# A routed FFN on one core: 256-row blocks of one expert in place of pairs of 128-row blocks, and weight splits moved

## The diff under test

A block is now 256 rows of one expert, and one step of the loop takes one block. A group of s tiles needs at most s + 7 such blocks instead of (2 s + 8) / 2 pairs, so the loop has 99 steps in place of 84, each with the same rows. In `hidden` one weight load now serves 256 columns: 12 matmuls with 256 columns in place of 24 with 128. In `output` the 24 matmuls stay (the hidden rows are the weights there) in another order, and one bias matmul replaces two. A step reads one expert number into a register in place of two, through another call, which leaves out the run-time check of its bounds.

W1 is split after the convolution of quads 2 and 3, no longer of quads 0 and 1, and `rank(0)` also comes after it. W2 is no longer split through PE: GpSimd scales it, ACT rounds the high half, and GpSimd subtracts, all ahead of the first scatter in GpSimd's order. Row loads and result stores take two blocks, or one at the end of a group with an odd count. The tables are set anew.

```diff
-NS = [2 * s + E for s in GS]
-S0 = [sum(NS[:g]) for g in range(G + 1)]
-P0 = [s // 2 for s in S0]
+NB = [s + E - 1 for s in GS]
+P0 = [sum(NB[:g]) for g in range(G + 1)]
 NP = P0[G]
...
-START = {6: 2, 7: 5, 8: 8, 9: 11, 10: 15, 11: 19, 12: 23, 13: 27, 14: 32, 15: 37}
-STATS = {2: 0, 3: 9, 4: 27}
-ROUTE = {1: 0, 2: 17, 3: 33, 4: 43}
-COMBINE = {0: 24, 1: 26, 2: 60, 3: 62, 4: 64, 5: 66, 6: 78, 7: 80, 8: 82, 9: 83}
+START = {6: 3, 7: 7, 8: 11, 9: 15, 10: 20, 11: 25, 12: 30, 13: 35, 14: 41, 15: 46}
+STATS = {2: 0, 3: 13, 4: 35}
+ROUTE = {1: 0, 2: 21, 3: 41, 4: 52}
+COMBINE = {0: 34, 1: 36, 2: 64, 3: 66, 4: 68, 5: 70, 6: 92, 7: 94, 8: 96, 9: 98}
...
+            pool.wait_ge(w2_in, 16)
+            for c in range(E):
+                w = slice(c * HID, (c + 1) * HID)
+                nc.gpsimd.tensor_scalar(YG[1][:, w], YG[1][:, w], W2S, 1.0, ALU.mult, ALU.mult).then_inc(w2_scaled, 1)
+            for c in range(E):
+                w = slice(c * HID, (c + 1) * HID)
+                pool.wait_ge(w2hi_made, c + 1)
+                nc.gpsimd.tensor_tensor(W2L[:, w], YG[1][:, w], W2H[:, w], ALU.subtract).then_inc(w2lo_made, 1)
 
             def scatter(g):
...
             for n in (2, 3):
                 plus_norm(n)
-            split_weights(E)
+            for c in range(E):
+                w2_high(c)
+            split_weights()
...
-            def expert(b):
-                return pe.value_load(BEI[0:1, b:b + 1], min_val=0, max_val=(E - 1) * P)
-
-            def hidden(p, es):
+            def expert(p):
+                return nc.values_load(BEI[0:1, p:p + 1], engines=(mybir.EngineType.PE,), min_val=0, max_val=(E - 1) * P,
+                                      skip_runtime_bounds_check_because="the count of ends at or under a block is at most seven")
+
+            def hidden(p, e):
                 pe.wait_ge(xT_made, p + 1)
                 at = p % 2 * 2 * BW
+                hi, lo = XT[:, at:at + BW], XT[:, at + BW:at + 2 * BW]
                 for h in range(2):
                     if p:
                         pe.wait_ge((loa_made, lob_made)[h], p)
-                    for t in range(2):
-                        hi, lo = XT[:, at + t * P:at + (t + 1) * P], XT[:, at + BW + t * P:at + BW + (t + 1) * P]
-                        for c in (2 * h, 2 * h + 1):
-                            o = PH[h][:, c % 2 * BW + t * P:c % 2 * BW + (t + 1) * P]
-                            wh = W1H[:, bass.ds(es[t] * C + c * P, P)]
-                            wl = W1L[:, bass.ds(es[t] * C + c * P, P)]
-                            nc.tensor.matmul(o, wh, hi, start=True, stop=False)
-                            nc.tensor.matmul(o, wh, lo, start=False, stop=False)
-                            last = nc.tensor.matmul(o, wl, hi, start=False, stop=True)
+                    for c in (2 * h, 2 * h + 1):
+                        o = PH[h][:, c % 2 * BW:(c % 2 + 1) * BW]
+                        wh = W1H[:, bass.ds(e * C + c * P, P)]
+                        wl = W1L[:, bass.ds(e * C + c * P, P)]
+                        nc.tensor.matmul(o, wh, hi, start=True, stop=False)
+                        nc.tensor.matmul(o, wh, lo, start=False, stop=False)
+                        last = nc.tensor.matmul(o, wl, hi, start=False, stop=True)
                     last.then_inc((ha_done, hb_done)[h], 1)
 
-            def output(p, es):
+            def output(p, e):
                 pe.wait_ge(loa_made, p + 1)
                 pe.wait_ge(lob_made, p + 1)
                 if p >= 2:
                     pe.wait_ge(y_made, p - 1)
-                for t in range(2):
-                    py = PY[p % 2][:, t * P:(t + 1) * P]
-                    nc.tensor.matmul(py, KH[:, H_B2M:H_B2M + P], B2[:, bass.ds(es[t], P)], start=True, stop=False)
-                    for c in range(C):
+                py = PY[p % 2]
+                nc.tensor.matmul(py[:, 0:BW], KH[:, H_B2M:H_B2M + P], B2[:, bass.ds(e, P)].unsqueeze(1).to_broadcast([P, 2, P]),
+                                 start=True, stop=False, skip_group_check=True)
+                for c in range(C):
+                    wh = W2H[:, bass.ds(e * C + c * P, P)]
+                    wl = W2L[:, bass.ds(e * C + c * P, P)]
+                    for t in range(2):
                         at = (p % 2 * C + c) * BW + t * P
-                        wh = W2H[:, bass.ds(es[t] * C + c * P, P)]
-                        wl = W2L[:, bass.ds(es[t] * C + c * P, P)]
-                        nc.tensor.matmul(py, HH[:, at:at + P], wh, start=False, stop=False)
-                        nc.tensor.matmul(py, HL[:, at:at + P], wh, start=False, stop=False)
-                        last = nc.tensor.matmul(py, HH[:, at:at + P], wl, start=False, stop=c == C - 1)
+                        o = py[:, t * P:(t + 1) * P]
+                        nc.tensor.matmul(o, HH[:, at:at + P], wh, start=False, stop=False, skip_group_check=True)
+                        nc.tensor.matmul(o, HL[:, at:at + P], wh, start=False, stop=False, skip_group_check=True)
+                    for t in range(2):
+                        at = (p % 2 * C + c) * BW + t * P
+                        o = py[:, t * P:(t + 1) * P]
+                        last = nc.tensor.matmul(o, HH[:, at:at + P], wl, start=False, stop=c == C - 1, skip_group_check=True)
                 last.then_inc(y_done, 1)
...
             for n in (0, 1):
                 convolve(n)
-            pe.wait_ge(w1_in, 16)
-            pe.wait_ge(b1_in, 16)
-            pe.wait_ge(kh_in, 16)
-            split_weights(0)
             for n in (0, 1):
                 xn_transpose(n)
             for n in (0, 1):
                 score(n)
-            rank(0)
             for n in (2, 3):
                 pe.wait_ge(score_made, n - 1)
                 h0_transpose(n)
...
             for n in (2, 3):
                 convolve(n)
-            pe.wait_ge(w2_in, 16)
-            split_weights(E)
+            pe.wait_ge(kh_in, 16)
+            rank(0)
+            pe.wait_ge(w1_in, 16)
+            pe.wait_ge(b1_in, 16)
+            split_weights()
```

More of the change, by code:

```diff
@@ L25 @@
 Q0 = [t // GT for t in T0]
-NS = [2 * s + E for s in GS]
-S0 = [sum(NS[:g]) for g in range(G + 1)]
-P0 = [s // 2 for s in S0]
+NB = [s + E - 1 for s in GS]
+P0 = [sum(NB[:g]) for g in range(G + 1)]
 NP = P0[G]
-NC = NP // 2
-TM, NSM = max(GS), max(NS)
+TM, NBM = max(GS), max(NB)
 BW = 2 * P
 CW = 2 * BW
+CH = [(g, p, min(2, P0[g + 1] - p)) for g in range(G) for p in range(P0[g], P0[g + 1], 2)]
+C0 = [[c[0] for c in CH].index(g) for g in range(G)] + [len(CH)]
+CB = [next(i for i, c in enumerate(CH) if c[1] <= p < c[1] + c[2]) for p in range(NP)]
 XR, YR = 4, 3
@@ L74, in sem @@
             return ctx.enter_context(nc.semaphore(name))
-        rows = [nc.dram_tensor(f"rows{b}", [P * NSM, P], F32, kind="Internal").ap() for b in range(2)]
-        yrows = [nc.dram_tensor(f"yrows{g}", [P * NS[g], P], F32, kind="Internal").ap() for g in range(G)]
-        rows_p = [rows[g % 2][0:P * NS[g], :].rearrange("(p b) d -> p (b d)", p=P) for g in range(G)]
+        rows = [nc.dram_tensor(f"rows{b}", [BW * (NBM + 1), P], F32, kind="Internal").ap() for b in range(2)]
+        yrows = [nc.dram_tensor(f"yrows{g}", [BW * NB[g], P], F32, kind="Internal").ap() for g in range(G)]
+        rows_p = [rows[g % 2][0:BW * NB[g], :].rearrange("(p b) d -> p (b d)", p=P) for g in range(G)]
         yrows_p = [r.rearrange("(p b) d -> p (b d)", p=P) for r in yrows]
@@ L120, in build @@
         IDX = sb("IDX", [P, 2 * TILES], I32)
-        BEF = sb("BEF", [1, NSM * (E - 1)])
-        BES = sb("BES", [1, NSM])
-        BEI = sb("BEI", [1, S0[G]], I32)
+        BEF = sb("BEF", [1, NBM * (E - 1)])
+        BES = sb("BES", [1, NBM])
+        BEI = sb("BEI", [1, NP], I32)
         IDLE = sb("IDLE", [P, 1])
@@ L129, in build @@
         HL = sb("HL", [P, 2 * C * BW], F16)
-        B1R = XHL[:, :].bitcast(F32)
+        B1R = X[:, TILES * P - E * HID:TILES * P]
         B2F, BT = HL[:, :].bitcast(F32), HH[:, 0:E * P]
-        ZW = NSM * P // 4
+        ZW = 2 * (NBM + 1) * P // 4
         ZERO = XB[:, 0:ZW]
@@ L155, in build @@
         w_done, whi_made, w_rest, wlo_made = sem("w_done"), sem("whi_made"), sem("w_rest"), sem("wlo_made")
+        w2_scaled, w2hi_made, w2lo_made = sem("w2_scaled"), sem("w2hi_made"), sem("w2lo_made")
         b2_zero, bt_made, b2_made = sem("b2_zero"), sem("bt_made"), sem("b2_made")
@@ L189, in chunk_cols @@
         def chunk_cols(ch):
-            g = group_of(2 * ch, P0)
-            at = (2 * ch - P0[g]) * BW
-            return g, slice(at, at + CW)
+            g, p, n = CH[ch]
+            return g, slice((p - P0[g]) * BW, (p - P0[g] + n) * BW), n * BW
         @block.sync
@@ L206, in load_rows @@
             def load_rows(ch):
-                g, c = chunk_cols(ch)
-                if 2 * ch == P0[g]:
+                g, c, w = chunk_cols(ch)
+                if ch == C0[g]:
                     sp.wait_ge(scattered[g], 2 * GS[g] * 16)
```

(94 more changed lines are left out.)

21 lines of the change are left out of this document (8 added, 13 removed).

## The program it belongs to

```python
# conv: h = LN(LN(x)); x1 = x + LN(x) + relu((adj @ h) @ W_rel + b_rel + h @ W_root)
def _L0_ffn_ref(x, Wg, bg, W1, b1, W2, b2):          # x here is LN(x1); the output is x1 + this
    gate_scores = jnp.einsum('bsd,ed->bse', x, Wg) + bg
    topk_scores, topk_idx = jax.lax.top_k(gate_scores, K)      # K = 2 of E = 8
    topk_probs = jax.nn.softmax(topk_scores, axis=-1)
    combine = ...                                    # probabilities at the two chosen experts
    for e in range(E):
        h = jax.nn.relu(jnp.einsum('bsd,hd->bsh', x, W1[e]) + b1[e])   # 128 -> 512
        y = jnp.einsum('bsh,dh->bsd', h, W2[e]) + b2[e]                # 512 -> 128
        out = out + combine[..., e:e + 1] * y
```

## Where the time went without the edit

| what | value |
|---|---|
| time, median of 3 runs | 927.74 us (927.34 to 937.48) |
| profiled execution: time, span | 933.23 us, 931.4 us |
| mean granted TensorE clock | 0.775 of full |
| PE matmul busy | 534.5 us (57%), 5,260 matmuls |
| PE weight loads busy | 421.6 us (45%) |
| DVE / ACT / POOL busy | 308.0 / 286.0 / 249.0 us |
| scatter on POOL (L280) | 128 x 968 ns |
| gather on POOL (L293) | 128 x 946 ns |
| chain that ended last | PE 49%, "issue" 23%, another core or an unknown queue 11%, ACT 7%, DVE 7% |

### One profiled run, no edit

One profiled execution on the slowest core, in us unless ns is written; L12 is line 12 of the kernel. 1 busy time (PEld: TensorE's weight loads), 2 busy tenths in 40 slices (PEclk: granted clock), 3 DMA queues, 4 the chain that ended last, 5 costly groups with the idle time before them and its releaser, 6 DMA issues.

```text
span 931.4 us, 16664 instructions
## 1 busy us (share of the span) xinstructions
PE 534.5 (57%) x5260; PEld 421.6 (45%) x5260; DVE 308.0 (33%) x1063; ACT 286.0 (31%) x586; POOL 249.0 (27%) x263
## 2 busy tenths in 40 slices
PE   5986652388657319887410087667328777615740
PEld 4365551277656308766210076446116666404630
DVE  7381560145417104656200043312002442101461
ACT  3454220165345106554200044223013333203310
POOL 1033017400420750000677400410740000471023
PEclk9777675599879658998755589869659999857985
DMA  8702001111211111221111111111211121111131
GB/s 330 320 20 77 18 31 52 48 53 47 60 44 52 49 42 52 65 63 39 51 65 51 34 36 46 52 63 50 54 45 56 46 74 68 52 51 34 47 106 54
DMA packets 33873, 60.52 MB, mean 65 GB/s; under 512 B 14595, under 2 KB 14851, under 8 KB 33157
## 3 DMA queue, kind: packets, MB, share of 16 engines
q1 hardware_dynamic: 19558, 31.65, 10.1%
q0 software_dynamic: 8192, 16.79, 6.1%
q10 hardware_dynamic: 6048, 11.01, 3.1%
HBM read 30.60 MB, written 28.84 MB: 64 GB/s over the span
## 4 chain that ended last, share of the span: by engine, by line
PE 49%; issue 23%; another core or an unknown queue 11%; ACT 7%; DVE 7%; POOL 1%; DMA 1%; ACTq 0%; DVEq 0%; SPq 0%; POOLq 0%
PE PH L904 10%; PE PY L921 6%; PE PH L906 5%; PE PH L905 5%; PE PY L923 4%; PE PY L922 4%; ACT XT L704 3%; PE PY L916 2%; PE PX L886 2%; PE PB L817 2%; POOL YG L293 1%; DVE HL L511 1%; PE PA L825 1%; PE PA L826 1%
## 5 line engine op out<-in xcount | busy, mean ns | idle before, releaser
L904 PE MATMUL PH<-XT,W1H 128*128 128x128 f16 x672 | 162.2, 243 | 145.2 <-ACT XT L704 51.0
L280 POOL DMA_INDIRECT rows<-XHL,IDX x128 | 124.0, 968 | 355.4 <-DVE IDX L492 317.9
L511 DVE SCALAR_TENSOR_TENSOR HL<-PH,HH 128x512 f16<-128x512 f32 x168 | 113.9, 689 | 314.4 <-ACT HH L711 294.6
L293 POOL DMA_INDIRECT YG<-yrows,IDX x128 | 121.1, 946 | 315.2 <-DMA yrows<-YB 277.2
L905 PE MATMUL PH<-XT,W1H 128*128 128x128 f16 x672 | 158.5, 238 | 34.9 <-issue 34.9
L906 PE MATMUL PH<-XT,W1L 128*128 128x128 f16 x672 | 158.3, 237 | 32.6 <-issue 32.6
L711 ACT ACTIVATE HH<-PH 128x512 f16<-128x512 f32 x168 | 99.5, 597 | 191.5 <-PE PH L906 133.6
L922 PE MATMUL PY<-W2H,HL 128*128 x672 | 146.8, 227 | 19.7 <-issue 19.7
L921 PE MATMUL PY<-W2H,HH 128*128 x672 | 146.8, 227 | 17.6 <-issue 17.4
L904 PEld LDWEIGHTS PH<-XT,W1H 128*128 x672 | 69.5, 103 | 191.0 <-issue 165.7
L923 PE MATMUL PY<-W2L,HH 128*128 x672 | 146.0, 226 | 14.1 <-issue 14.1
(11 more groups left out here) (185 smaller groups left out, 604.6 us busy)
## 6 DMA issues: line engine op xcount, KB each, us to landing
XB<-rows SPq DMA_DIRECT2D x42, 256.0 KB, 2.7
yrows<-YB ACTq DMA_DIRECT2D x42, 256.0 KB, 2.0
rows<-XB SPq DMA_DIRECT2D x2, 2560.0 KB, 14.6
YG<-in_w SPq DMA_DIRECT2D x2, 2048.0 KB, 11.6
out<-X SPq DMA_DIRECT2D x16, 256.0 KB
X<-in_x SPq DMA_DIRECT2D x3, 1024.0 KB, 12.4
ADJ<-in_adj SPq DMA_DIRECT2D x32, 64.0 KB, 2.8
rows<-XHL,IDX POOLq DMA_INDIRECT x128
```

The source lines that it names most:

```text
L280: nc.gpsimd.indirect_dma_start(rows[g % 2], bass.IndirectOffsetOnAxis(ap=IDX[:, col:col + 1], axis=0), XHL[:, src:src + 2 * P].bitcast(F32 ...
L293: nc.gpsimd.indirect_dma_start(YG[g % 2][:, dst:dst + P], None, yrows[g], bass.IndirectOffsetOnAxis(ap=IDX[:, col:col + 1], axis=0)).then_ ...
L511: nc.vector.scalar_tensor_tensor(HL[:, at:at + 2 * BW], PH[h][:, :], 0.0, HH[:, at:at + 2 * BW], ALU.max, ALU.subtract).then_inc((loa_made ...
L904: nc.tensor.matmul(o, wh, hi, start=True, stop=False)
```

## Expected

The prediction took the kernel as bound by GpSimd's indirect DMAs, during which PE nearly stands still, and otherwise by PE's own steps. From 928 us it took 17 us for the loop and 9 us for the opening: 902 us, between 866 and 948.

## Measured

The edit saved 9.5% of the run time.

| | before | after |
|---|---|---|
| time, median of 10 runs | 930.74 us | 843.38 us (835.85 to 845.4) |
| ratio | | 0.9051, 95% interval 0.9009 to 0.9094 |
| profiled execution: time, span | 933.23 us, 931.4 us | 844.72 us, 842.6 us |
| mean granted TensorE clock | 0.775 | 0.740 |
| matmuls in the record | 5,260 | 4,759 |

What follows compares the result with a forecast made beforehand.

Steps and rivals of the forecast that it cites:

- The cost of a step: PE's undisturbed loop: 4.8 us a step (hidden layer 1.6, gap 0.75, output 2.0), against 5.86 us a pair before.
- the distances between matmuls: Hidden layer: 24 matmuls some 87 ns apart (2.1 us) become 12 some 130 ns apart (1.6 us).
- The sum over the steps: Whole loop: 99 steps take 475 us where 84 pairs took 492 us, a gain of 17 us.
- The gap: Ahead of the hidden layer: about 1.3 us, mostly two register loads; 0.75 us with one load and no check.
- a rival: Gap isn't register loads, stays 1.3 us: step 5.4 us, 99 steps 43 us more, near 962 us; slower had chance 0.22.
- 18% more steps: Loop: 99 steps in place of 84 pairs, at 4.8 against 5.86 us each, still a gain of 17 us.
- The opening: Before the loop: 9 us saved, as W2's split of about 10 us leaves PE while W1's moves but stays.
- The first scatter: In the opening: it waits for GpSimd's subtraction of W2 and so starts at about the same time.
- The stretches under GpSimd's indirect DMAs: PE all but stands still, 39 matmuls in 50 us; some 280 us of the DMAs inside the loop stay.
- DVE and ACT stayed under PE's time: In the loop: both do 18% more steps but stay under PE's time for one.

## Review

### Why the prediction was wrong: right direction, wrong cost of a step

**The main cause.** What the change gained is the second set of register instructions (PE's loads of an expert number and the arithmetic that makes weight addresses from it). With two experts in a pair, PE's instruction list had 40 register instructions beside 54 matmuls (2 loads of expert numbers, 4 for their checks, 34 for weight addresses); with one expert in a step it has 18 beside 41. PE got through the old list in 5.8 us and through the new one in 3.0 us. Two runs show it from both sides:

| kernel | matmuls, register instructions | step | time |
|---|---|---|---|
| before, 84 pairs | 54, 40 | 5.79 us | 930.74 us |
| before, no checks | 54, 36 | 5.19 us | 892.51 us |
| before, no checks, one expert's register for both blocks | 54, 18 | 3.04 us | 796.32 us |
| after, 99 blocks | 41, 18 | 2.99 us | 843.38 us |
| after, hidden layer in 24 narrow matmuls | 53, 18 | 3.01 us | 852.91 us |
| the same with the output's order of before, the expert number in two registers | 54, 36 | 5.22 us | 964.6 us |

Loading the same number into two registers took the whole gain away and 4% more (964.6 us against 928.42 for the kernel before run beside it). Using one register in the kernel before gave more than the whole change (796.32 us, with a second block's rows sent through the first block's expert). Between the last two rows of the table, 18 register instructions cost 2.21 us a step, some 0.12 us each on average; as a cost of the instruction that is an estimate from below, since with 18 of them the matmuls stand 56 ns apart without a break and hide them. The average covers unlike things: between the second and the third row, one load fewer took 0.67 us from the stretch of transposes and gap (0.90 to 0.23 us), eight addresses fewer took 0.77 us from the hidden layer (2.11 to 1.34 us), and nine fewer took 0.64 us from the output (2.09 to 1.45 us).

**The cost of a step: the direction right, the size wrong.** The prediction took a step for 4.8 us (hidden layer 1.6, output 2.0, gap 0.75); it took 2.98 us (1.31, 1.45, and no gap), so that 99 steps without disturbance come to 295 us in place of the 475 us that it reckoned. The step that failed is the reading of the distances between matmuls. It treated the 87 ns between the hidden matmuls as a cost of the matmuls themselves, to be saved only by making fewer and wider ones, and left the output, with the same 24 matmuls, at 2.0 us. But the timeline before the change held the sign against that, in the middle of the output (start us, us, ...):

```profile
734.91 0.22 PE L921 MATMUL PY<-W2H,HH 128*128 x1
734.96 0.22 PE L922 MATMUL PY<-W2H,HL 128*128 x1
735.02 0.22 PE L923 MATMUL PY<-W2L,HH 128*128 x1
735.13 0.22 PE L921 MATMUL PY<-W2H,HH 128*128 x1
```

Three matmuls stand 50 to 60 ns apart, and the next three, with the next address, start 110 ns later. The array can do one in some 56 ns, fresh weights included; the rest was the instruction list. With 24 narrow hidden matmuls put back into the changed kernel, 24 of them took 1.34 us, against 1.31 us for 12 wide ones, so weights used for 256 columns gained 0.03 us a step.

The Trainium skill, "TensorE: Matmul & The Clock Gate", section "Back-to-back issue gap", gives about 81 ns for a sustained stream of weight loads and 128-column matmuls, and about 56 ns for matmuls by themselves. The traces here differ from it: with a weight load ahead of each, they stand 56 ns apart where the register instructions are few (24 in 1.34 us), and on average 80 to 87 ns where they are many (26 in 2.08 us, 24 in 2.10 us); the measurement decides.

**The sum over the steps: counted as if all were undisturbed.** The prediction multiplied an undisturbed step, one with neither other work nor indirect DMAs beside it, by all steps (84 times 5.86 us against 99 times 4.8 us). That failed too, the other way: with the measured 2.98 us the same sum gives 928 - (492 - 295) = 731 us even without the 9 us for the opening, and the kernel took 843. Where the norm, convolution and scoring of later rows stand between the steps, a step took 4.96 us on average (346.73 to 436.07 us), against 6.26 us for a pair before; what limits it there was not tried. At the start of GpSimd's last scatter of rows 15.5 us were gained (575.67 against 591.22 us), and at the last gather of results 89 us (811.32 against 900.29 us). Behind that scatter the trace has 36 pairs before and 42 steps after, so that undisturbed steps would give 36 x 5.86 - 42 x 2.98 = 86 us, an estimate; 73 us were measured. So the step cost explains the gain where the steps follow each other, and that the forecast came within 60 us owes something to two errors that pull against each other.

**The gap: its owner right in kind, too small in effect.** The prediction put the 1.3 us ahead of the hidden layer down to the two register loads, with a rival by which it was something else and the kernel would end near 962 us. It was the register work: in the kernel before, without checks, the stretch of transposes and gap fell from 1.68 to 0.90 us, and with one register to 0.23 us. The trace before shows it outright: in the gap PE's list has the two loads, 0.30 us each, at 736.90 and 737.55 us, each followed by its check (0.15 and 0.02 us), and gets to the wait ahead of the hidden layer only at 738.34 us. The waits named ACT's row copy for the gap (11.6 us in ten pairs), which had been done by then and was not the cause: the copy itself is the same after the change, and the wait is gone. That not even 0.75 us was left comes from the rest of the step: where PE's instruction list runs ahead of its array, a register load is hidden too. In the changed kernel the load still takes 0.30 us, but it starts at 692.41 us, among the output's matmuls and 0.98 us before the hidden layer that needs it (693.39 us).

**The check alone is a smaller matter.** Leaving the checks out gave the kernel before 35 us (892.51 against 927.75 us), but putting one check back into the changed kernel cost 0.1 us a step and about 9 us (851.98 against 843.38 us, with ratios to before whose intervals overlap): there the list has room for it.

**18% more steps: right that they cost.** The prediction set 99 cheaper steps against 84. With narrow matmuls and one register in both, 84 pairs take 796.32 us and 99 steps 852.91 us, 57 us more. Fifteen undisturbed steps of 3.0 us would be 45 us of that, an estimate; how the rest divides among disturbed steps, the moved opening, the tables and the order was not taken apart.

**The opening: 9 us expected, none gained.** The first copy of expert rows starts at 105.77 us, at 105.46 us before. The first scatter started at about the same time, as forecast (58.63 us, 59.56 us before). W2's split did leave PE, but it went onto ACT ahead of W1's rounding (4.15 us, for which PE stood idle 0.58 us), and W1's split itself got longer: it ran from 20.8 to 43.7 us before and from 46.55 to 76.4 us after, since PE was granted the half clock through most of it. Stretches of W1's split, at first full clock and then half, before and after (stretch, its length, busy us and count of PE, PE's loads, DVE, ACT and POOL, granted clock, DMA share, GB/s):

```profile
20.90:34.40 13.50, 13.50 (x31) 4.21 (x30) 9.47 (x43) 5.59 (x11) 0.00 (x0) 0.98 1.03 409
34.40:43.00 8.60, 8.54 (x11) 1.93 (x9) 0.00 (x0) 2.38 (x6) 0.00 (x0) 0.50 0.82 339
```

```profile
46.50:53.80 7.30, 6.71 (x18) 1.90 (x16) 6.85 (x10) 5.91 (x12) 6.51 (x6) 0.97 0.00 1
53.80:76.30 22.50, 22.35 (x29) 6.16 (x29) 13.25 (x54) 6.82 (x12) 16.07 (x17) 0.50 0.14 43
```

Twenty-two us at half clock in place of nine are about 7 us lost, an estimate from these rows, and nearly what leaving W2 off PE should have given; no run took the opening apart.

**What the prediction had right.** The stretches under GpSimd's indirect DMAs stayed as they were: 26 matmuls from 450 to 500 us, 39 before. DVE and ACT stayed under PE's time in the undisturbed loop (16.73 and 26.42 us of 38.00).

### What to carry to other kernels

Where matmuls take their addresses from registers, count PE's register instructions beside its matmuls and look at the distances between matmuls one by one: equal matmuls that stand 55 ns apart and then 110 to 130 ns at each new address were here the mark of an engine paced by its instruction list, not by its array. Make fewer addresses (here one index for a step in place of two) before making matmuls wider; the order of the output's matmuls changed neither the count of register instructions nor, clear of noise, the time (847.05 against 843.38 us). In this kernel the gain of one register a step was bought with 18% more steps; the run that kept the 84 pairs and used one register took 796 us, but it leaves out the second block's own expert, so that is a mark for what one register could be worth without the extra steps, and not a kernel to use.

### What the runs showed of the hardware that was not expected

- A check of a register's bounds, two instructions on PE, cost 0.3 us each in a list that paced PE (5.79 to 5.19 us for two) and 0.1 us in one that didn't (2.99 to 3.09 us).
- While PE was busy on the split of W1, the granted clock fell to one half and stayed there: before the change after a stretch busy throughout at 0.98 (13.50 us of 13.50), after the change for 22.35 us busy of 22.50 (clock 0.50, which is 1.2 GHz). The split of W2 in the kernel before, matmuls of the same shape without those that have a single row of weights, kept 1.00 (10.03 us busy of 10.50). Busy PE is not always PE at the full clock; what in that work brought it down was not tried.
- While GpSimd issues indirect DMAs, PE's matmuls come far apart: after the change from 486.85 to 519.04 us one in 2.1 to 3.5 us, with 1.8 to 3.2 us of idle time ahead of each, all "issue", with no wait that the profile shows. Before the change there are such stretches too (477.83 to 502.33 us). No run here tried the cause.
